# Splitting transfers over 125 partitions into 112 and 13 in an eight-core audio tower

**Profile.** How to read it: one execution, slowest core, us unless ns; L and a number is a source line. 1 busy time by engine, 2 the same in 40 slices (tenths; PEclk the granted TensorE clock), 3 DMA queues, 4 the chain that set the end, 5 groups by cost and what they waited for, 6 DMA issues and landing times. The chain is left out here.

```text
span 446.2 us, 4230 instructions; the slowest of 8 cores (443.6 to 446.2 us)
## 1 busy us (share of the span) xinstructions
PE 322.5 (72%) x1304; PEld 183.6 (41%) x1304; DVE 299.0 (67%) x446; ACT 232.1 (52%) x382; POOL 207.8 (47%) x310
## 2 busy tenths in 40 slices
PE   0639594479579556267587484499999899989990
PEld 0215251233244122133232243264684468567770
DVE  1256368997999989999899975967665424352111
ACT  0245849779557877346678565466360324234320
POOL 1000200985757067929578846735732562244320
PEclk9976967599869878859888867879999999999996
DMA  4944710205218210002202225010000000000002
GB/s 126 263 192 158 266 70 1 94 0 189 95 35 292 94 51 1 0 0 95 94 0 95 76 99 203 27 67 0 0 1 1 1 1 1 0 2 0 1 3 95
DMA packets 6374, 31.12 MB, mean 70 GB/s; under 512 B 588, under 2 KB 1088, under 8 KB 3530
## 3 DMA queue, kind: packets, MB, share of 16 engines
q1 hardware_dynamic: 6346, 30.79, 20.3%
HBM read 29.76 MB, written 1.02 MB: 69 GB/s over the span
## 5 line engine op out<-in xcount | busy, mean ns | idle before, releaser
L699 PE MATMUL bank<-sbuf,ident 128*128 128x500 f32 x96 | 56.9, 726 | 0.0
L668 PE MATMUL bank<-bc,pick 96*128 96x250 bf16 x96 | 21.2, 314 | 48.1 <-DVE sbuf L1148 35.8
L1381 POOL TENSOR_TENSOR sbuf<-sbuf 128x500 f32<-128x500 f32 x24 | 33.7, 1433 | 35.5 <-DVE sbuf L1139 24.4
L1381 POOL TENSOR_TENSOR sbuf<-s1buf,sbuf 128x500 f32<-128x500 f32 x24 | 31.1, 1320 | 34.4 <-DVE s1buf L1139 17.5
L1155 DVE TENSOR_TENSOR_SCAN sbuf<-bank,sbuf 128x500 f32<-128x500 f32 x32 | 37.8, 1186 | 0.5 <-DVE tbuf L1204 0.4
L668 PEld LDWEIGHTS bank<-bc,pick 96*128 96x128 bf16 x96 | 7.7, 106 | 70.7 <-DVE sbuf L1148 46.0
L1389 POOL TENSOR_SCALAR rB<-mv 125x2 f32<-125x2 f32 x10 | 3.2, 322 | 70.8 <-DVE mv L1088 70.5
L1148 DVE TENSOR_TENSOR sbuf<-sbuf,bank 128x500 f32<-128x500 f32 x48 | 31.0, 646 | 1.7 <-PE bank L668 1.7
L699 PEld LDWEIGHTS bank<-sbuf,ident 128*128 128x128 f32 x96 | 20.7, 238 | 16.2 <-issue 15.6
L1155 DVE TENSOR_TENSOR_SCAN sbuf<-wout,sbuf 128x500 f32<-128x500 f32 x16 | 24.1, 1506 | 0.4 <-DVE tbuf L1204 0.2
L1155 DVE TENSOR_TENSOR_SCAN wout<-wout 128x500 f32<-128x500 f32 x16 | 22.4, 1403 | 1.0 <-DVE tbuf L1204 1.0
(11 more groups left out here) (269 smaller groups left out, 879.7 us busy)
## 6 DMA issues: line engine op xcount, KB each, us to landing
stage<-w_t SPq DMA_DIRECT2D x8, 1024.0 KB, 5.8
stage<-gate_t SPq DMA_DIRECT2D x4, 1024.0 KB, 19.0
stage<-up_t SPq DMA_DIRECT2D x4, 1024.0 KB, 7.2
stage<-down_t SPq DMA_DIRECT2D x4, 1024.0 KB, 5.8
win<-w_in SPq DMA_DIRECT2D x1, 3072.0 KB, 12.4
wout<-w_out SPq DMA_DIRECT2D x1, 1024.0 KB, 5.8
tbuf<-x SPq DMA_DIRECT2D x1, 1000.0 KB
win<-x SPq DMA_DIRECT2D x1, 1000.0 KB
```

The source lines that it names most:

```text
L668: last = mm(bank[n][:, k * SEQ:(k + 1) * SEQ], one_hot, bc[b][:, :], start=True, stop=True)
L699: last = mm(bank[YBANK][:, 0:2 * SEQ], ident[:, :], sx_pairs[slot // 2][:, :, k, :], start=i % GROUPS + k == 0, stop=i % GROUPS == GROUPS ...
L1381: G.tensor_tensor(sx[step % SLOTS].rearrange("p (s n) -> p s n", s=2), dtu[b][:, c, :].unsqueeze(1).to_broadcast([P, 2, SEQ]), bb[:, 2 * g ...
```

**Starting point.**

| what | value |
|---|---|
| device time, median of 3 runs | 449.43 us (449.18 to 451.75) |
| profiled execution, span of its slowest core | 446.2 us (cores 443.6 to 446.2) |
| busy share of the span | TensorE 72%, VectorE 67%, ScalarE 52%, GpSimd 47% |
| granted TensorE clock, mean of a core | 0.864 to 0.875 |
| moved by DMA on the core | 31.12 MB, 70 GB/s over the span |
| x, per stream | one load of 1000 KB and one of 500 KB |
| output | four stores of 250 KB |
| tables and biases | 500, 250, 125 and 125 KB |

**Computes.**

```python
h = _L0_tok_ref(x)                       # softmax(q^T k) applied to v, 16 x 250 x 512
h = h + _L0_attn_ref(_layernorm(h), ...) # selective scan, 16 states, 250 steps
h = h + _L0_ffn_ref(_layernorm(h), w_gate, w_up, w_down)     # ternary weights
h = h + _L1_attn_ref(_layernorm(h), W_in, b_in, W_out, b_out, gamma, beta)
h = h + _L1_ffn_ref(_layernorm(h), W1, W2)                   # quantised activation
return h
```

**Patch.** Every DMA over 125 partitions is issued as two: one over partitions 0 to 111, one over 112 to 124. What waits for such transfers waits for twice the count. The bytes, the planned order and all arithmetic stay as they are.

```diff
+    WIDE = TK // 16 * 16
...
+            wide, rest = slice(0, WIDE), slice(WIDE, TK)
+
             def load_x(b):
                 src = x[b].rearrange("(g p) n -> p g n", p=TK)
-                sp.dma_start(qkv[b][:, 0:4, :], src[:, 0:4, :]).then_inc(x_in[b], 16)
-                sp.dma_start(qkv[b][:, 4:6, :], src[:, 4:6, :]).then_inc(xv_in[b], 16)
+                for rows in (wide, rest):
+                    sp.dma_start(qkv[b][rows, 0:4, :], src[rows, 0:4, :]).then_inc(x_in[b], 16)
+                for rows in (wide, rest):
+                    sp.dma_start(qkv[b][rows, 4:6, :], src[rows, 4:6, :]).then_inc(xv_in[b], 16)
...
-                for dst, src in ((cosb, rot_cos), (sinb, rot_sin)):
-                    sp.dma_start(dst, src.rearrange("(a p) n -> p a n", a=NT)).then_inc(bias_in, 16)
-                sp.dma_start(bkv, b_in.partition_broadcast(TK)).then_inc(bias_in, 16)
-                sp.dma_start(bout, b_out.partition_broadcast(TK)).then_inc(bias_in, 16)
+                for rows in (wide, rest):
+                    for dst, src in ((cosb, rot_cos), (sinb, rot_sin)):
+                        sp.dma_start(dst[rows], src.rearrange("(a p) n -> p a n", a=NT)[rows]).then_inc(bias_in, 16)
+                    sp.dma_start(bkv[rows], b_in.partition_broadcast(TK)[rows]).then_inc(bias_in, 16)
+                    sp.dma_start(bout[rows], b_out.partition_broadcast(TK)[rows]).then_inc(bias_in, 16)
...
-                sp.dma_start(out[b, j * TK:(j + 1) * TK, :], hB[b][:, j, :]).then_inc(out_stored, 16)
+                for rows in (wide, rest):
+                    sp.dma_start(out[b, j * TK:(j + 1) * TK, :][rows], hB[b][rows, j, :]).then_inc(out_stored, 16)
...
-            sp.wait_ge(out_stored, 16 * NT * STREAMS)
+            sp.wait_ge(out_stored, 2 * 16 * NT * STREAMS)
```

More of the change, by code:

```diff
@@ L581, in scores @@
                 if c == 0:
-                    pe.wait_ge(x_in[b], 16 * (b + 1))
+                    pe.wait_ge(x_in[b], 32 * (b + 1))
                 claim(c % 2)
@@ L588, in transpose_v @@
             def transpose_v(b):
-                pe.wait_ge(xv_in[b], 16 * (b + 1))
+                pe.wait_ge(xv_in[b], 32 * (b + 1))
                 for half in range(2):
@@ L1244, in add_bias_kv @@
                 if b + j == 0:
-                    dve.wait_ge(bias_in, 64)
+                    dve.wait_ge(bias_in, 128)
                 for o in range(2):
@@ L1425, in add_bout @@
                 if b == 0:
-                    pool.wait_ge(bias_in, 64)
+                    pool.wait_ge(bias_in, 128)
                 for j in range(NT):
```

**Effect.** Change in run time: -3.2%.

The changed kernel takes 435.22 us (median; 433.44 to 437.44) against 449.53 us for the kernel before in the same measurement: a ratio of 0.9679, 95% interval 0.9638 to 0.9720, or 14.3 us less. The profiled execution spans 433.3 us on its slowest core, core 1 (cores 425.8 to 433.3).

A forecast was written before the change was run, and what follows sets the result against it. The prediction took both ends of the kernel to wait for transfers over 125 partitions on few DMA engines. From 449.4 us it took about 10 for the head and 4 for the tail: 435.5 us, range 430 to 443.

The forecast's parts named there:

- A transfer over 125 partitions uses five of 16 DMA engines: Both ends: transfers over 125 partitions run as if on five of 16 engines, share 0.31 to 0.33, 124 to 127 GB/s.
- The head, 7 to 11 us: Start of the kernel: faster loads of x and an earlier second piece of gate_t save 7 to 11 us net.
- 6.5 us for the scores: Head: TensorE's first scores, at 14.21 us, wait for x; at full rate x takes about 7.5 us, saving 6.5 us.
- The second term: Head: most of VectorE's 4.8 us wait for the second piece of gate_t, which shares engines with x, goes.
- The head's gain is carried to the end: From 40 us on: VectorE is near full, so the head's gain carries on, less some microseconds.
- The tail, 3 to 5 us: Last stores: end about 4 us after the last add instead of 9, less four more issues: 3 to 5 us.
- The tables in the middle end no wait: Between head and tail: the loads of tables end no wait that was seen; no gain counted.
- The other side: Every transfer: 13 partitions on one engine or extra issues filling the queue delay later loads, 452 us; chance of slower 0.02.

**Why the prediction was right.**

The forecast was 435.5 us (430 to 443) and the time 435.22 us, by the mechanism that it named: both ends of the kernel waited for transfers that ran on few of the DMA engines. That the two numbers lie 0.3 us apart is luck, since terms that were off cancelled, as told below.

**A transfer over 125 partitions uses five of 16 DMA engines: right, and the main cause of the 14.3 us.** The forecast took it from the share of 0.31 at 124 to 127 GB/s while such a transfer ran alone, and from 20 small packets in four stores. Cutting every transfer into 95, 25 and 5 partitions, each of which also runs on five engines, left the time at 451.7 us against 451.04 us; 112 and 13, on 16 and 13 engines, gave 435.22 us against 449.53; 100 and 25, on ten and five, gave 443.59 us, in one run, against 450.65. More transfers in flight bring nothing, more engines bring the gain. The Trainium skill states the rule on its page DMA: Bandwidth & Descriptors, in the section Why a DMA increments its semaphore by 16 and not by 1: the DMA is split over the largest number of engines up to 16 that divides the slowest dimension of both its source and its destination, and, for a DMA issued as here, over the lowest-numbered ones. This case's traces agree, with 5, 16 and 13, 10 and 5, and three times 5 small packets to an output tile, and with a share that stays at 0.31 however many such transfers are queued, as if on the same five engines. The same page, under Rules for kernel authors, advises against two transfers to disjoint halves of the partitions, as both spread over all 16 engines, and for one transfer over 128 partitions instead; one over 125 partitions did not spread so, and here the kernel with two was 3.2% faster than the one with one.

**The head, 7 to 11 us: right; its terms were a little off.** The forecast had 6.5 us for the scores, by an x that lands in about 7.5 us. They start 5.5 us earlier in the mean of cores, at 8.5 us, and on the slowest core at 9.35 us, so this term was too large by about 1 us. The second term, most of VectorE's wait of 4.8 us for the second piece of the weight gate_t, was right: it fell to 1.13 us on the slowest core, and from 4.7 to 1.2 us in the mean. The forecast put this wait down to engines that gate_t shares with x. The trace shows a second way that it did not name: SyncE itself was held up in issuing two small loads of weights behind x, so that gate_t was issued from 8.84 us on before and from 4.97 us on after; no run separates the two. A wait of 2.07 us for the fourth piece came in its place (1.5 us in the mean), and TensorE's wait of 1.22 us for the v part of x, which the forecast had not counted, went away. Together the step after the scores came 9.2 us earlier. Splitting the loads of x alone gave 11.7 us, a little over the range (10.9 us by cores at equal clocks), of them 9.6 us by x of stream 0. What x of stream 1 adds is less certain, some 2 us: every run with only stream 0 split was longer than every run with both (440.2 to 443.45 against 438.94 to 439.89 us), but the intervals of their ratios overlap.

**The head's gain is carried to the end: right, for a reason that holds only in part.** The forecast reasoned that VectorE is near full from 40 us on, and took some microseconds off for TensorE's clock and for pieces that come no earlier. These are stretches of the kernel before: from and to, length, then the busy us of TensorE, its weight loads, VectorE, ScalarE and GpSimd, and the clock, the DMA share and the GB/s:

```profile
37.50:60.00 22.50, 17.12 (x43) 8.54 (x44) 13.02 (x19) 16.22 (x18) 2.71 (x14) 0.80 0.66 221
60.00:100.00 40.00, 25.49 (x92) 13.26 (x91) 34.71 (x46) 29.16 (x58) 20.44 (x14) 0.76 0.07 27
...
220.00:260.00 40.00, 24.55 (x80) 11.25 (x81) 38.77 (x46) 24.97 (x42) 27.95 (x29) 0.84 0.20 76
260.00:300.00 40.00, 28.29 (x114) 16.61 (x112) 28.27 (x50) 23.20 (x28) 23.11 (x50) 0.78 0.29 105
300.00:330.00 30.00, 30.00 (x121) 18.27 (x120) 21.20 (x48) 17.54 (x35) 17.55 (x37) 1.00 0.00 1
```

VectorE is 13.02 of 22.5 us busy up to 60 us, nearly full only from 60 to 260 us, and behind 300 us TensorE is the full engine (30.00 of 30 us). The gain passed through all of these: the first scan came 9.7 us and the last addition 10.5 us earlier in the mean of the cores. The clock took nothing back over the whole: the cores' means were 0.864 to 0.875 before and 0.873 to 0.885 after.

**The tail, 3 to 5 us: right, with the price of the issues misread.** From the last addition to the end took 9.3 us before and 4.6 us after, in the mean of cores; splitting the stores alone took the time from 451.04 to 446.6 us. The forecast charged up to 0.84 us for each of four more issues. That is a quarter of 3.37 us, which is the time from the first issue to the end of the last, with waits in it; three of the four issues took 0.26 to 0.32 us and one 1.04 us. After the change seven of the eight took 0.34 to 0.48 us and one 1.37 us, those of 13 partitions (0.44 to 0.48) no less than most of those of 112, and the price at the end was 1.3 us: the last issue ended 2.35 us behind the last addition instead of 1.07.

**The tables in the middle end no wait: borne out as far as the runs go.** Splitting only the loads of x and only the stores gained 11.7 and 4.4 us, together already more than the 14.3 us of the whole, and the last addition came no earlier with the tables split too (425.1 us in the mean of the cores) than with only the loads of x split (424.3 us). No run splits the tables alone.

**The other side, 13 partitions on one engine or a full queue: did not happen.** The 13 partitions went to 13 engines, by the 29 small packets to a pair of stores, and SyncE's issue of x of stream 1, which had stood for 10.44 us in its second load, took 1.15 us for the two parts of that load.

**What to carry to other kernels.**

Look at the DMA share while one transfer runs alone: a share well below one at a steady rate says that it uses only some of the engines, and the small packets to a transfer count them (here five to a store of 125 partitions, 29 to a pair of 112 and 13). A partition count with no large divisor up to 16, as 125 has, is worth cutting into a multiple of 16 and a rest, but only where something waits for the transfer: of the three kinds cut here the loads at the very start and the last stores paid, and nothing shows a gain from the tables in the middle. Transfers on a few engines also hold back whatever is queued behind them, on those engines and in the queue that issues them, so price the loads behind as well as the one that is cut. And a transfer that now takes all engines takes them from others: most of the new wait for the fourth piece of gate_t went away when x of stream 1 was left on five (1.57 to 0.55 us).

**What the runs showed of the hardware that was not expected.**

- With x loaded faster, the cores no longer start together. In the profile of the change the first scores start between 7.46 and 9.50 us (before: 13.38 to 14.29), and the cores end 7.5 us apart instead of 2.6, so the slowest core gains 12.9 us where the mean gains 15.2. The wider start comes with the loads of x: with these alone split it was 7.74 to 9.05 us, with the stores alone split 13.43 to 14.22 us. After the change one core of each of the pairs 0 and 1, 2 and 3, 4 and 5 starts 1.6 to 1.9 us behind the other. No run here isolates the reason.
- SyncE's queue stands when five engines are behind. With x of stream 1 whole, issuing its second load took 15.19 us on core 1 when only stream 0 was split, and the two parts of that load took 1.21 us when both were. Nothing waited for SyncE there, since the next load needed a slot that came free only at 31 us. At the head of the kernel before it may have cost time: the small load of w_dt held SyncE for 3.08 us, and the pieces of gate_t behind it, for which VectorE waits, were issued 3.9 us later than after the change. SyncE's issues on the slowest core, before and then after:

```profile
5.11 3.08 SPq L500 DMA_DIRECT2D wdt<-w_dt  x1
8.84 4.12 SPq L512 DMA_DIRECT2D stage<-gate_t  x4
14.19 10.44 SPq L497 DMA_DIRECT2D win<-x  x1
```

```profile
3.42 0.85 SPq L505 DMA_DIRECT2D wdt<-w_dt  x1
4.97 2.94 SPq L517 DMA_DIRECT2D stage<-gate_t  x4
9.86 1.15 SPq L502 DMA_DIRECT2D win<-x  x2
```
